# Lists of the first mixture: the one-hot laid out with its lanes side by side, a list's 64 matmuls in eights over a period, two sets of buffers

## The edit

`hot_lo`, `hot_hi` and `val` change their layout: the token chunk `c` (64 of them) was the innermost axis and becomes the outer one, so that the 128 moving columns of a matmul lie side by side, and so do its 16 stationary ones. The compared operand `lane`, which ScalarE wrote in period 2, goes; `iota_b` is read with a broadcast over the chunks instead, and the token's lane number `lo_b` is now broadcast along the innermost axis. The 64 matmuls of a list are spread over the 8 steps of a period, 8 in each. `hot_lo`, `val` and the PSUM regions `lp` and `lists` exist twice. One-hot rows and values of the next expert are made over the whole period, and `join_list` moves into the period after. The lists start one period later (`LIST = SUM + 3`).

```diff
@@ -1133,7 +1133,8 @@
     SLOT0 = 4
     SUM = 1 + (BITS - SLOT0) // HC
     SUM_AT = {"thr": (SUM, 2), "count": (SUM, 4), "eq": (SUM, 5), "sel": (SUM + 1, 1)}
-    LIST = SUM + 2
+    LIST = SUM + 3
+    PART = NT // HC
 
     def count_at(i, j):
 
@@ -1167,10 +1168,10 @@
         incl, pos = sb("f_incl", [P, E0, NT]), sb("f_pos", [P, E0, NT])
         posi, hi_i, lo_i = (sb("f_" + n, [P, E0, NT], I32) for n in ("posi", "hi_i", "lo_i"))
         hi_b, lo_b = sb("f_hi_b", [P, E0, NT], BF16), sb("f_lo_b", [P, E0, NT], BF16)
-        lane = sb("f_lane", [P, P, NT], BF16)
-        hot_lo = sb("f_hot_lo", [P, P, NT], BF16)
-        hot_hi = sb("f_hot_hi", [P, W, NT], BF16)
-        val = sb("f_val", [P, 2, W, NT], BF16)
+        iota_b = sb("f_iota_b", [P, P], BF16)
+        hot_lo = [sb(f"f_hot_lo{u}", [P, NT, P], BF16) for u in range(2)]
+        hot_hi = sb("f_hot_hi", [P, NT, W], BF16)
+        val = [sb(f"f_val{u}", [P, NT, 2, W], BF16) for u in range(2)]
         col_i, col_b = sb("f_col_i", [P, NT], I32), sb("f_col_b", [P, NT], BF16)
         halves_in = sb("f_halves_in", [2 * W, P])
         join_i, join = sb("f_join_i", [2 * W, W], I32), sb("f_join", [2 * W, W])
@@ -1181,8 +1182,8 @@
         tot1, tot = bank[0][:, 0:1], bank[0][:, 0:E0]
         turned, thr_t = bank[1][:], bank[1][:, 0:P]
         pre, col = (bank[i][:].rearrange("p (e c) -> p e c", e=E0) for i in range(2))
-        lp, lists = bank[0][0:2 * W, 0:P], bank[1][:, 0:W]
-        w1_in, w2_in, w_hi, w_lo, lane_ok = (g.sem("s_" + n) for n in ("w1_in", "w2_in", "w_hi", "w_lo", "lane"))
+        lp, lists = ([x[0:2 * W, 0:P] for x in bank], [x[:, P:P + W] for x in bank])
+        w1_in, w2_in, w_hi, w_lo = (g.sem("s_" + n) for n in ("w1_in", "w2_in", "w_hi", "w_lo"))
         x_in = [g.sem(f"s_x_in{u}") for u in range(2)]
         r_in = [g.sem(f"s_r_in{u}") for u in range(2)]
         hp_ok, h_ok, lo_ok, yp_ok, y_ok = (g.sem("s_" + n) for n in ("hp", "h", "lo", "yp", "y"))
@@ -1284,18 +1285,18 @@
                         pe.matmul(bank[0][:], g.tri[:], flat, start=True, stop=True)
                         pe.matmul(bank[1][:], g.ones[:], flat, start=True, stop=True).then_inc(pre_ok, 1)
 
-                def half_list(e, r):
+                def list_part(e, r):
                     if r == 0:
                         pe.wait_ge(hot_ok, e + 1)
-                    for c in range(NT // 2 * r, NT // 2 * r + NT // 2):
-                        last = pe.matmul(lp, val[:, :, :, c].rearrange("p i w -> p (i w)"), hot_lo[:, :, c],
+                    for c in range(PART * r, PART * r + PART):
+                        last = pe.matmul(lp[e % 2], val[e % 2][:, c, :, :].rearrange("p i w -> p (i w)"), hot_lo[e % 2][:, c, :],
                                          start=(c == 0), stop=(c == NT - 1))
-                    if r == 1:
+                    if r == HC - 1:
                         last.then_inc(lp_ok, 1)
 
                 def join_list(e):
                     pe.wait_ge(in_ok, e + 1)
-                    pe.matmul(lists, halves_in[:], join[:], start=True, stop=True).then_inc(list_ok, 1)
+                    pe.matmul(lists[e % 2], halves_in[:], join[:], start=True, stop=True).then_inc(list_ok, 1)
 
                 def extra(i, j):
                     if i == 0 and j == 0:
@@ -1307,10 +1308,9 @@
                             choose(what)
                     e = i - LIST
                     if 0 <= e < E0:
-                        if j in (1, 2):
-                            half_list(e, j - 1)
-                        elif j == 5:
-                            join_list(e)
+                        list_part(e, j)
+                    if 0 <= e - 1 < E0 and j == 2:
+                        join_list(e - 1)
 
                 pe.wait_ge(w_lo, 1)
                 for i in range(NG + 1):
@@ -1341,9 +1341,6 @@
                         for dst in (h32[j % 2][:], hs[i % 2][0][:, j, :]):
                             act.activation(dst, hp[j % 4][:], ACT.Gelu_apprx_tanh,
                                            bias=b1[:, j:j + 1], scale=1.0 / WS).then_inc(h_ok, 1)
-                        if i == 2:
-                            ls = slice(P // HC * j, P // HC * j + P // HC)
-                            act.copy(lane[:, ls, :], g.iota_f[:, ls].unsqueeze(2).to_broadcast([P, P // HC, NT])).then_inc(lane_ok, 1)
 
             @block.vector
             def _(dve):
@@ -1425,30 +1422,29 @@
                     then(dve.tensor_copy(lo_b[:], lo_i[:]))
                     then(dve.tensor_copy(hi_b[:], hi_i[:]))
 
-                def hot_rows(e, quarter):
-                    if quarter == 0:
-                        dve.wait_ge(lane_ok, HC)
-                    if quarter == 0 and e:
-                        dve.wait_ge(lp_ok, e)
-                    ls = slice(32 * quarter, 32 * quarter + 32)
-                    dve.tensor_tensor(hot_lo[:, ls, :], lo_b[:, e, :].unsqueeze(1).to_broadcast([P, 32, NT]), lane[:, ls, :],
-                                      ALU.is_equal).then_inc(stepe, 1)
+                def hot_rows(e, q):
+                    if q == 0 and e >= 2:
+                        dve.wait_ge(lp_ok, e - 1)
+                    cs = slice(NT // 4 * q, NT // 4 * q + NT // 4)
+                    dve.tensor_tensor(hot_lo[e % 2][:, cs, :], lo_b[:, e, cs].unsqueeze(2).to_broadcast([P, NT // 4, P]),
+                                      iota_b[:].unsqueeze(1).to_broadcast([P, NT // 4, P]), ALU.is_equal)
 
                 def values(e):
-                    dve.tensor_tensor(hot_hi[:], hi_b[:, e, :].unsqueeze(1).to_broadcast([P, W, NT]), lane[:, 0:W, :],
-                                      ALU.is_equal).then_inc(stepe, 1)
-                    dve.wait_ge(stepe, 5 * e + 5)
-                    dve.tensor_scalar(val[:, 0, :, :], hot_hi[:], g.part_f[:, 0:1], None, ALU.mult)
-                    dve.tensor_tensor(val[:, 1, :, :], hot_hi[:], col_b[:].unsqueeze(1).to_broadcast([P, W, NT]),
+                    dve.tensor_tensor(hot_hi[:], hi_b[:, e, :].unsqueeze(2).to_broadcast([P, NT, W]),
+                                      iota_b[:, 0:W].unsqueeze(1).to_broadcast([P, NT, W]), ALU.is_equal).then_inc(stepe, 1)
+                    dve.wait_ge(stepe, e + 1)
+                    dve.tensor_scalar(val[e % 2][:, :, 0, :], hot_hi[:], g.part_f[:, 0:1], None, ALU.mult)
+                    dve.tensor_tensor(val[e % 2][:, :, 1, :], hot_hi[:], col_b[:].unsqueeze(2).to_broadcast([P, NT, W]),
                                       ALU.mult).then_inc(hot_ok, 1)
 
                 def halves_out(e):
                     dve.wait_ge(lp_ok, e + 1)
-                    dve.tensor_copy(halves_in[:], lp).then_inc(in_ok, 1)
+                    dve.wait_ge(list_ok, e)
+                    dve.tensor_copy(halves_in[:], lp[e % 2]).then_inc(in_ok, 1)
 
                 def list_out(e):
                     dve.wait_ge(list_ok, e + 1)
-                    dve.tensor_copy(g.elist[:, e, :], lists)
+                    dve.tensor_copy(g.elist[:, e, :], lists[e % 2])
 
                 def prepare():
                     then(dve.tensor_copy(by_chunk[:], g.probs.rearrange("p e (q c) -> p q e c", c=PER)))
@@ -1464,6 +1460,7 @@
 
                 def joining():
                     then(dve.tensor_copy(col_b[:], col_i[:]))
+                    then(dve.tensor_copy(iota_b[:], g.iota_f[:]))
                     then(dve.memset(go_on[:, :, 0:1], 0.0))
                     then(dve.tensor_scalar(join[:], join_i[:], float(W), None, ALU.is_equal))
                     then(dve.tensor_scalar(grpf[0:2 * W, 0:W], join_i[:], float(2 * W), float(P), ALU.is_equal, ALU.mult))
@@ -1495,15 +1492,16 @@
                         if i < NG and j >= 1:
                             low(i, j - 1)
                         e = i - LIST
-                        if 0 <= e < E0:
+                        if 0 <= e - 1 < E0:
                             if j == 0:
-                                values(e)
+                                halves_out(e - 1)
                             elif j == 4:
-                                halves_out(e)
-                            elif j == 6:
-                                list_out(e)
-                        if 0 <= e + 1 < E0 and j >= 4:
-                            hot_rows(e + 1, j - 4)
+                                list_out(e - 1)
+                        if 0 <= e + 1 < E0:
+                            if j % 2 == 0:
+                                hot_rows(e + 1, j // 2)
+                            elif j == HC - 1:
+                                values(e + 1)
                         if i == 2 and j == 0:
                             joining()
                         if i >= 2 and j == 0:
```

## The computation

```python
flat_probs = probs.transpose(2, 0, 1).reshape(E, T)          # E = 8, T = 8192
scores, token_idx = jax.lax.top_k(flat_probs, k=capacity)    # capacity = 1024
tok = flat_x[token_idx]
h = jax.nn.gelu(jnp.einsum('ecd,edh->ech', tok, W1) + b1[:, None, :])
out_tok = jnp.einsum('ech,ehd->ecd', h, W2) + b2[:, None, :]
routed = jnp.zeros_like(flat_x).at[token_idx.reshape(-1)].add(...)
shared = jax.nn.gelu(jnp.einsum('gsd,dh->gsh', x, Ws1) + bs1)
shared = jnp.einsum('gsh,hd->gsd', shared, Ws2) + bs2
```

## The kernel as it stood

| | before |
|---|---|
| median of 3 runs | 3932.76 us (3927.35 to 3939.12) |
| the profiled execution | 3938.92 us |
| its span in the trace | 3937.1 us |
| TensorE (PE) busy | 3277.7 us, 83% of the span |
| VectorE (DVE) busy | 1821.9 us, 46% |
| ScalarE (ACT) busy | 1417.8 us, 36% |
| mean granted TensorE clock | 0.856 of full speed |

### One profiled run, no edit

One profiled execution on the slowest core, in us unless ns is written; L12 is line 12 of the kernel. 1 busy time (PEld: TensorE's weight loads), 2 busy tenths in 40 slices (PEclk: granted clock), 3 DMA queues, 4 the chain that ended last, 5 costly groups with the idle time before them and its releaser, 6 DMA issues. The chain is left out here.

```text
span 3937.1 us, 56055 instructions
## 1 busy us (share of the span) xinstructions
PE 3277.7 (83%) x17860; PEld 2110.9 (54%) x17861; DVE 1821.9 (46%) x4388; ACT 1417.8 (36%) x2237; POOL 1161.8 (30%) x1250
## 2 busy tenths in 40 slices
PE   4767785888676899997998688888638999999998
PEld 2223322666465565565676466666535666566665
DVE  5556566555343643234654465556472222222222
ACT  4555574333233532234554333334152112121111
POOL 5221111333455000003554110001004555455554
PEclk7565556999776998898999899999758999999999
DMA  7644431111354211114443111111114655545553
GB/s 180 117 89 94 82 66 40 45 44 44 102 189 155 89 57 36 45 44 114 94 97 62 54 44 33 32 43 43 32 54 108 162 131 133 152 122 138 167 140 91
DMA packets 297726, 350.93 MB, mean 89 GB/s; under 512 B 48443, under 2 KB 235901, under 8 KB 297597
## 3 DMA queue, kind: packets, MB, share of 16 engines
q1 hardware_dynamic: 208380, 263.91, 22.9%
q0 software_dynamic: 47616, 59.84, 8.9%
q10 hardware_dynamic: 41600, 25.50, 2.1%
HBM read 235.20 MB, written 118.07 MB: 90 GB/s over the span
## 5 line engine op out<-in xcount | busy, mean ns | idle before, releaser
L2541 PE MATMUL k_h<-k_w,k_xT 128*128 x1280 | 578.5, 595 | 0.7 <-DVE k_xT L2608 0.7
L2616 DVE TENSOR_TENSOR k_it<-k_h,k_sl 128x512 f32<-128x512 f32 x160 | 110.7, 692 | 628.5 <-ACT k_sl L2588 628.5
L520 DVE TENSOR_REDUCE m_all<-b_ring 128x4 f32<-128x1024 f32 x256 | 299.6, 1213 | 200.1 <-PE b_ring L374 200.1
L374 PE MATMUL b_ring<-b_ks,b_qs 48*128 48x256 f16 x2048 | 264.8, 392 | 142.3 <-ACT b_ring L465 126.5
L2628 POOL DMA_INDIRECT out_dram<-k_y,k_di x160 | 257.1, 1607 | 345.6 <-DMA out_dram<-k_y,k_di 154.4
L2541 PEld LDWEIGHTS k_h<-k_w,k_xT 128*128 128x128 f32 x1280 | 231.9, 191 | 232.3 <-issue 232.2
L2526 PE MATMUL k_yp<-k_wo,k_iT 128*128 x1280 | 306.1, 382 | 0.9 <-ACT k_iT L2580 0.9
L465 ACT ACTIVATE b_ring<-b_ring 128x1024 f32<-128x1024 f32 x256 | 252.4, 1009 | 31.3 <-PE b_ring L374 21.7
L2588 ACT ACTIVATE k_sl<-k_h 128x512 f32<-128x512 f32 x160 | 95.8, 599 | 463.7 <-PE k_h L2541 463.7
L374 PEld LDWEIGHTS b_ring<-b_ks,b_qs 48*128 48x128 f16 x2048 | 86.0, 114 | 317.1 <-ACT b_ring L465 230.0
L2526 PEld LDWEIGHTS k_yp<-k_wo,k_iT 128*128 128x128 f32 x1280 | 232.5, 192 | 27.4 <-issue 1.6
(11 more groups left out here) (377 smaller groups left out, 6211.7 us busy)
## 6 DMA issues: line engine op xcount, KB each, us to landing
k_w<-in_L_ffn_w_dram SPq DMA_DIRECT2D x128, 512.0 KB
k_wo<-in_L_ffn_wo_dram SPq DMA_DIRECT2D x64, 512.0 KB
g_w<-in_L_ffn_W_dram SPq DMA_DIRECT2D x16, 1024.0 KB
b_qs<-q SPq DMA_DIRECT2D x48, 256.0 KB, 12.1
a_xt<-in_L_attn_x_dram SPq DMA_DIRECT2D x8, 1024.0 KB, 5.7
xs<-a_xs SPq DMA_DIRECT2D x16, 512.0 KB, 4.6
q<-a_q SPq DMA_DIRECT2D x16, 512.0 KB, 3.7
q_rows<-a_qrow SPq DMA_DIRECT2D x8, 1024.0 KB, 4.4
```

What stands on the lines that cost most here:

```text
L374: last = pe.matmul(out[:, par, UH * pair:UH * pair + UH], qs[u][rows, l0 + pair, P * c:P * c + P], ks[u][rows, l0 + pair, k0:k0 + UH], sta ...
L520: dve.tensor_reduce(g.m_all[:, c, h0:h0 + 4].rearrange("p (i a) -> p a i", a=2), ring[i % RING][:].rearrange("p a (i t) -> p a i t", i=2), ...
L2541: last = pe.matmul(h[u % 2][:, m, :], xT[u % 2][:, k, :], w01[:, place, m, k, :], start=(k == 0), stop=(k == DC - 1))
L2616: dve.tensor_tensor(it[u % 2][:], h[u % 2][:, 1, :], sl[:], ALU.mult).then_inc(it_ok, 1)
```

## Forecast, written ahead of the run

TensorE was taken to bound the stage. A period of 21.6 + 5 + 1.6, or 28.2 us, is 11.2 us less, 90 us over eight lists: 3843 us, range 3815 to 3870.

## On the chip

Faster: a run takes 2.7% less time than it did.

| | before | after |
|---|---|---|
| median of the runs | 3935.94 us (3927.35 to 3939.43, 4 runs) | 3828.86 us (3816.7 to 3843.9, 4 runs) |
| span of the profiled execution | 3937.1 us | 3828.1 us |
| mean granted TensorE clock | 0.856 | 0.866 |
| VectorE busy | 1821.9 us | 1859.1 us |
| ScalarE busy | 1417.8 us | 1409.3 us |

The ratio after to before is 0.9733, with a 95% interval of 0.9694 to 0.9772: 107 us less.

The account below looks back on a forecast made before the run.

Parts of the forecast that it names:

- TensorE bounds the stage: Hidden-layer stage with the lists: TensorE is busy throughout, VectorE 10.74 of 36 us, so what leaves TensorE leaves the end.
- a list matmul between 55 and 109 ns: List matmuls: no slower than one of 256 columns, about 109 ns, no faster than half; 64 take 3.5 to 7.0 us.
- A period without a list at 21.6 us: The period's 144 shared-network matmuls, at the rate ahead of the lists (267 in 40 us, full clock), take 21.6 us.
- Each change from the network's matmuls to a list's and back at 0.2 us: Interruptions of the network's matmuls by list runs: eight changes of kind per period, 0.2 us each, 1.6 us.
- The sum: Period after the change: 21.6 + 5 + 1.6, or 28.2 us, which is 11.2 us less per list.
- The period before was taken at 39.4 us: Period amid the lists before the change: 210 matmuls at 192 records in 36 us take 39.4 us.
- The fall of the time was forecast at 90 us: Whole kernel: 11.2 us less per period gives 90 us over eight lists.
- Runs of eight leave the clock at its full level: TensorE amid the lists: runs this short should keep the full clock, where the granted clock was 0.81.
- The way to a slower kernel: Eight interruptions per period hold the lower clock throughout: 52 us per period, 12.4 more, about 4032 us; slower has chance 0.03.
- VectorE pays about 2.3 us per one-hot operation: VectorE's one-hot rows: 1.21 us may become about 2.3; some 19 us busy per 28 us period, bursts covered by four buffers.
- ScalarE's copies that fill `lane`: The copies of `lane` that ScalarE loses lie off the path; no size given.

## Afterwards

### Why the kernel became faster, and where the prediction missed

**The main cause.** The 128 moving columns of a list matmul lay 128 bytes apart, and TensorE took one such matmul every 217 ns; laid side by side, one every 56 ns. Over 64 matmuls that is 64 x 0.161 = 10.3 us of the 12.3 us by which a list's period fell (38.6 to 26.3 us). It was shown from both sides. With the spreading and the two sets of buffers but the old layout, the pace was 217 ns, the period 36.6 us and the kernel 0.5% faster (ratio 0.9951). With the new layout alone in the old schedule, a run of 32 fell from 7.11 to 1.95 us, the period was 25.2 us and the kernel 2.4% faster (0.9755), within the interval of the whole change (0.9733, from 0.9694 to 0.9772). With the stationary columns alone put back to the old layout, the pace was 60 ns and the period 26.5 us.

The page "SBUF — State Buffer" of the Trainium skill, section "Door 1: The DMA port swizzle", says that SBUF gives full bandwidth while consecutive accesses hit the same 16-byte line, and that an access which crosses to a new line pays a penalty, so that bf16 can stride up to 8 elements for free. The trace agrees in direction: a step of 64 elements cost 217 ns against 56, a factor of 3.9, while the same step in the 16 stationary columns cost 4 ns. No other step was tried, so that it is the line, and where the cost begins, is not shown here.

**The rest is the clock.** These are busy times by stretch in the kernel before: the first run of a list, the products behind it, the second run (stretch, length, busy time and instructions of PE, PEld, DVE, ACT and POOL, then the granted clock).

```profile
1501.80:1508.80 7.00, 7.00 (x33) 3.54 (x32) 0.69 (x1) 0.07 (x1) 0.00 (x0) 0.81 0.25 74
1508.85:1513.60 4.75, 4.75 (x20) 2.39 (x19) 0.67 (x1) 1.27 (x2) 0.00 (x0) 0.56 0.00 0
1513.60:1520.60 7.00, 7.00 (x33) 3.53 (x32) 0.02 (x1) 0.00 (x0) 0.00 (x0) 0.70 0.00 0
```

Behind a run of 7.11 us the granted clock was 0.56, near the lower of its two levels (1.2 of 2.4 GHz), and six first products took 2.74 us instead of 1.46, though TensorE was recorded as busy throughout. After the change, and with the spreading alone, the layout alone or the stationary columns put back, the clock among the lists is 1.00. What this was worth is an estimate from the rows: without a list matmul a step is 2.60 us at full clock, so a period of eight steps, 64 matmuls at 217 ns, two changes to list matmuls at 0.2 us and the join at 0.3 us would be 35.4 us; 38.6 were measured, 3.2 more.

Either half of the change is enough to keep the clock up: the layout alone with runs of 1.95 us, or the spreading alone with eights of 1.91 us at the old pace. So the two halves don't add. And the spreading has a price, six more changes of kind per period at 0.2 us. The three terms make the whole: 10.3 + 3.2 - 1.2 = 12.3 us. The stage fell by 15.8 us with the spreading alone (492.7 to 476.9), by 105.4 with the layout alone, and by 98.4 with both.

**The prediction, point by point.**

- TensorE bounds the stage, so what leaves it leaves the end: right. The stage fell by 98.4 us, and eight times the fall of a period is 98 us.
- With the columns side by side, a list matmul between 55 and 109 ns, "say 5" us for 64: this is the term that was mis-sized. It was 56 ns, close to the lower bound, so 64 take 3.6 us. The upper bound came from matmuls of 256 columns, and half as many columns simply took half as long; the weight load ahead of each, 90 ns in its record, was hidden.
- A period without a list at 21.6 us, from the count of matmuls ahead of the lists: 0.8 too much, since that stretch also holds 11 other matmuls, four pairs of which take 1.02 us each. Without a list matmul a step is 2.60 us at full clock (first products at 1533.64 and 1536.24 us, with the layout alone), so 20.8 for eight.
- Each change from the network's matmuls to a list's and back at 0.2 us, an estimate that named no row: right. A step with a run of eight is 3.26 us (1533.49 to 1536.75 us), and 3.26 - 2.60 - 8 x 0.056 leaves 0.21. With the layout alone a step with a run of 32 is 4.60 us (1549.78 to 1554.38), which leaves the same.
- The sum: a period of 28.2 us against 26.3 measured, and 11.2 us saved per list against 12.3. Worked out again, 20.8 + 3.6 + 1.6 and 0.3 for the join, which the sum left out, is 26.3. The period before was taken at 39.4 us, 0.8 too much as well, so this error and that of the period without a list cancel in the difference; that was luck. What stays is the list's term, 1.4 too much, less the 0.3 of the join. The fall of the time was forecast at 90 us. The stage fell by 98.4, so 8.4 more, which is about eight times the 1.1 missed; the medians fell by 107, and the remaining 9 us are within the 12 us by which the stages that the change leaves alone differ between executions.
- Runs of eight leave the clock at its full level: right, 1.00 among the lists. The way to a slower kernel, that eight interruptions per period would hold the clock down throughout, did not come about. What the prediction did not see is that the layout alone does this too, with two runs of 32.
- VectorE pays about 2.3 us per one-hot operation, where it paid 1.2, and hides it: right, 2.28 us. It was busy for 22.6 of 36 us amid the lists, and TensorE stayed busy for all 36. The page "VectorE: DVE Perf Modes" of the Trainium skill, section "Mode 2×_1P — pack two bf16 into one 32-bit read", asks for 16-bit operands with a step of one; the innermost broadcast of `lo_b` has none. The trace agrees: 1217 ns became 2284 for the same 2048 elements, and it was 2284 too with the old layout and the other operand, `iota_b`, broadcast innermost.
- ScalarE's copies that fill `lane`, which the change takes out, lie off the path: right. From 1340 to 1380 us ScalarE was busy for 23.08 us before and 17.70 after, and TensorE finished 294 and 295 matmuls.

### What to carry to other kernels

An engine that is busy all the time may still be fed slowly: compare its instructions in a stretch with those of another stretch, and the pace of one kind of them with that of another (here 217 ns for 128 columns, where a matmul of 256 columns took 109). Put the axis that TensorE streams innermost, even where that halves the rate of the engine that writes it, as long as that engine has idle time (here VectorE paid 1.07 us more in each of four operations per list, and TensorE saved 10.3 us per list). And spreading small matmuls between large ones is not free: each change of kind took about 0.2 us, so once the operand was fast, two runs of 32 gave a shorter period, 25.2 us, than eight runs of 8, 26.3 us. Here the layout alone, the smaller change, brought 3836.32 us against 3828.86 for all of it, a difference within the spread of the runs.

### What the hardware showed that was not expected

- A strided stationary operand hardly matters while a strided moving one does: with 16 columns apart, the weight load's record went from 90 to 106 ns and the pace from 56 to 60 ns; with the 128 moving columns apart as well, the pace was 217 ns.
- The strided matmul did not slow down with the clock: a run of 32 took 7.11 us in stretches with a granted clock of 0.81 and 0.70, and at 1.00, in runs of eight, the pace was 217 ns as well. So in these rows only the products between the runs paid for the lowered clock.
- The clock fell amid runs in which TensorE's records leave no gap. Runs of 7.11 us at 217 ns per matmul were followed by products at about half speed (2.74 us instead of 1.46); runs of 1.91 us at the same pace, and runs of 1.95 us at 56 ns, were not. What in the long runs brings the clock down was not tried.
